# Three stages in one block: waits on counts in place of the barriers between stages

**Profile.** How to read it: one execution, slowest core, us unless ns; L and a number is a source line. 1 busy time by engine, 2 the same in 40 slices (tenths; PEclk the granted TensorE clock), 3 DMA queues, 4 the chain that set the end, 5 groups by cost and what they waited for, 6 DMA issues and landing times. The chain is left out here.

```text
span 1186.8 us, 32576 instructions
## 1 busy us (share of the span) xinstructions
PE 1092.2 (92%) x9444; PEld 937.5 (79%) x9444; DVE 966.9 (81%) x3001; ACT 827.6 (70%) x2606; POOL 676.1 (57%) x998
## 2 busy tenths in 40 slices
PE   5999999999999999799999999974189999999967
PEld 3777878887777877688888888863189999999954
DVE  3888888888888886278999999882789999999944
ACT  3677777777777776478888888852867777777731
POOL 4555565555555554236888888884625455455530
PEclk8999999999999999899999999975589999999979
DMA  6334443344334433365666666640844444444449
GB/s 214 146 145 164 165 164 145 145 157 151 145 145 161 169 140 104 108 148 154 166 162 166 165 173 168 171 116 28 318 125 125 126 123 125 125 122 127 119 182 386
DMA packets 182530, 183.57 MB, mean 155 GB/s; under 512 B 83925, under 2 KB 162343, under 8 KB 177112
## 3 DMA queue, kind: packets, MB, share of 16 engines
q1 hardware_dynamic: 168968, 154.33, 42.2%
q0 software_dynamic: 13392, 27.17, 6.7%
HBM read 73.06 MB, written 108.37 MB: 153 GB/s over the span
## 5 line engine op out<-in xcount | busy, mean ns | idle before, releaser
L1889 POOL DMA_INDIRECT expert_out<-e_y,e_target x144 | 138.6, 963 | 139.2 <-ACT e_y L1755 129.1
L693 POOL TENSOR_SCALAR p_p<-p_p,p_inv 128x256 f32<-128x256 f32 x384 | 193.9, 522 | 2.0
L479 ACT ACTIVATE p_p<-p_psS,p_negmax 128x256 f32<-128x256 f32 x384 | 176.6, 473 | 7.5 <-DVE p_negmax L579 7.3
L1455 POOL DMA_INDIRECT slot_rows<-l_row,l_sloti x128 | 147.0, 1149 | 31.8 <-issue 31.1
L579 DVE TENSOR_REDUCE p_negmax<-p_psS 128x2 f32<-128x512 f32 x192 | 123.0, 681 | 24.3 <-PE p_psS L384 24.3
L691 POOL TENSOR_TENSOR p_idle<-p_inv 128x1 f32<-128x1 f32 x64 | 12.4, 194 | 196.9 <-DVE p_inv L587 196.9
L400 PE MATMUL p_psT<-ident,p_p 128*128 128x128 f32 x768 | 109.5, 279 | 1.8 <-ACT p_pT L500 1.7
L500 ACT ACTIVATE p_pT<-p_psT 128x512 f32<-128x512 f32 x128 | 76.8, 600 | 44.6 <-PE p_psT L400 44.5
L400 PEld LDWEIGHTS p_psT<-ident,p_p 128*128 128x128 f32 x768 | 87.5, 142 | 20.2 <-issue 16.9
L1730 ACT ACTIVATE e_x_high<-e_psX 128x256 fp32r<-128x256 f32 x144 | 55.2, 383 | 61.4 <-PE e_psX L1653 59.0
L492 ACT ACTIVATE p_kT<-p_psA,p_bqk 128x512 f32<-128x512 f32 x64 | 43.7, 684 | 76.6 <-PE p_psA L320 76.5
(11 more groups left out here) (220 smaller groups left out, 3738.6 us busy)
## 6 DMA issues: line engine op xcount, KB each, us to landing
slot_rows<-p_blank SPq DMA_DIRECT2D x33, 1568.0 KB, 5.8
rel_scratch<-l_sq SPq DMA_DIRECT2D x64, 384.0 KB
e_row<-slot_rows SPq DMA_DIRECT2D x144, 96.0 KB, 2.0
l_bias<-rel_scratch SPq DMA_DIRECT2D x128, 96.0 KB
e_w<-expert_out SPq DMA_DIRECT2D x8, 1536.0 KB, 22.2
p_x<-in_xT SPq DMA_DIRECT2D x32, 256.0 KB, 2.9
p_x<-in_xT SPq DMA_DIRECT2D x64, 128.0 KB, 3.1
e_row<-slot_rows SPq DMA_DIRECT2D x144, 34.0 KB, 1.9
```

The lines of the kernel that those rows point to most:

```text
L479: last = nc.scalar.activation(p[:, b, j, :], psS[u][:, g, :], ACT.Exp, bias=negmax[:, b, j:j + 1], scale=1.0, accum_out=total[:, b, j:j + 1])
L693: last = nc.gpsimd.tensor_scalar(p[:, b, j, :], p[:, b, j, :], inv[:, b, j:j + 1], 1.0, ALU.mult, ALU.mult)
L1455: self.nc.gpsimd.indirect_dma_start(self.slots[:, :], bass.IndirectOffsetOnAxis(self.sloti[:, n, j:j + 1], 0), self.row[:, n % KEEP, j, :] ...
L1889: nc.gpsimd.indirect_dma_start(places[:, :], bass.IndirectOffsetOnAxis(target[:, k:k + 1], 0), y[:, k % 4, :], None).then_inc(s_sent[k % 4 ...
```

**Old kernel.**

| | before |
|---|---|
| median of three runs | 1191.46 us |
| the profiled execution: its time, its span | 1188.61 us, 1186.8 us |
| granted TensorE clock, mean | 0.948 |
| TensorE busy (matmul) | 1092.2 us, 92% |
| VectorE, ScalarE, GpSimd busy | 966.9, 827.6, 676.1 us |
| the chain that ended last, by engine | PE 23%, DMA 4%, DVE 1% |

**Computes.**

```python
def tok(x, ...):                       # stage 1: 16384 tokens in, 4096 out
    q, k, v = heads(x @ w_qkv.T + b_qkv)
    q = q.reshape(B, 12, 1, 4, 64, 16).max(axis=3)         # pooled queries
    attn = softmax(einsum('bhwqd,bhwkd->bhwqk', q * 16 ** -0.5, k))
    return merge(einsum('bhwqk,bhwkd->bhwqd', attn, v)) @ w_proj.T + b_proj

def attn(x, ...):                      # stage 2: 64 tokens of a sequence, relative positions
    scores = (einsum('bhqd,bhkd->bhqk', Q, K) + einsum('bhqd,qkd->bhqk', Q, rel_emb[rel_idx])) * scale
    return merge(einsum('bhqk,bhkd->bhqd', softmax(scores), V)) @ Wo + bo

def ffn(x, ...):                       # stage 3: 16 experts, 4 for each token
    t = rmsnorm(x) * scale
    vals, idx = top_k(t @ gate_w.T + gate_b, 4)
    w = softmax(vals) / 4
    y = swiglu(t @ w1[e] + b1[e]) @ w2[e] + b2[e]          # for the experts e in idx
    return x + 4 * sum_of(y * w)

h = tok(x)
h = h + attn(layernorm(h))
h = h + ffn(layernorm(h))
```

**Change tried.** One block holds all three stages. An engine that is done with its part of a stage goes on to the next, where it waits for the counts of five semaphores that say that stage 1 is done, or of two for stage 2. The semaphores live until the end of the kernel. The diff without its changes of indentation; `wait_first` stands likewise in the five programs of stage 2, `wait_second` in those of stage 3.

```diff
-def pool_attention(nc, hall, slots, biases, ident, hmask, lw, ew, a):
+def pool_attention(nc, sems, block, stages, hall, slots, biases, ident, hmask, lw, ew, a):
...
-        sem = lambda n: c.enter_context(nc.semaphore(n))
+        sem = lambda n: sems.enter_context(nc.semaphore(n))
...
-        s_blank = [sem(f"p_slots_blanked{n}") for n in range(2)]
+        s_blank = stages.blanked
...
-        s_h = sem("p_h_done")
+        s_h = stages.tokens
...
-        with nc.Block() as block:
...
-                for n in range(2):
-                    sp.wait_ge(s_blank[n], 16 * ((PIECES - n + 1) // 2))
...
 def local_attention(...):
...
-        s_slot = sem("l_slots_done")
-        s_entry = sem("l_entry_done")
+        s_slot = stages.places
+        s_entry = stages.entries
...
-        with nc.Block() as block:
...
             @block.tensor
             def _(pe):
+                stages.wait_first(pe)
                 pe.wait_ge(lw.loaded, lw.count)
...
+class Stages:
+    def __init__(self, nc, c, ew):
+        self.ew = ew
+        self.tokens = c.enter_context(nc.semaphore("p_h_done"))
+        self.blanked = [c.enter_context(nc.semaphore(f"p_slots_blanked{n}")) for n in range(2)]
+        self.places = c.enter_context(nc.semaphore("l_slots_done"))
+        self.entries = c.enter_context(nc.semaphore("l_entry_done"))
+
+    def wait_first(self, engine):
+        engine.wait_ge(self.tokens, NT)
+        engine.wait_ge(self.ew.biased, 16)
+        for n in range(2):
+            engine.wait_ge(self.blanked[n], 16 * ((PIECES - n + 1) // 2))
+
+    def wait_second(self, engine):
+        engine.wait_ge(self.places, NT)
+        engine.wait_ge(self.entries, NT)
...
 def experts(...):
...
-        with nc.Block() as block:
...
             @block.sync
             def _(sp):
+                stages.wait_second(sp)
...
-        with ExitStack() as e:
-            ew = ExpertInputs(nc, e, a)
+        ew = ExpertInputs(nc, c, a)
+        stages = Stages(nc, c, ew)
+        with nc.Block() as block:
...
-            experts(nc, hall, cum, slots, sr, places, biases, ident, ew, out)
+            experts(nc, c, block, stages, hall, cum, slots, sr, places, biases, ident, ew, out)
```

More of the change, by code:

```diff
@@ L718, in local_attention, with _, load, clear @@
-def local_attention(nc, hall, cum, slots, sr, ident, hmask, scratch, lw, ew):
+        @block.sync
+        def _(sp):
+            for dst, src in loads_qk:
+                sp.dma_start(dst, src).then_inc(s_wqk, 16)
+            def load(n):
+                wait(sp, s_xal, n - 1)
+                wait(sp, s_xbl, n - 1)
+                cols = slice(n * TOK, (n + 1) * TOK)
+                for dst, src in ((x[:, n % 2, 0, :], a["xT"][0:128, cols]),
+                                 (x[0:64, n % 2, 1, :], a["xT"][128:D, cols]),
+                                 (x[64:128, n % 2, 1, :], a["xT"][128:D, cols])):
+                    sp.dma_start(dst, src).then_inc(s_x[n % 2], 16)
+            load(0)
+            sp.dma_start(eb[:, :], a["b12"]).then_inc(s_eb, 16)
+            for dst, src in loads:
+                sp.dma_start(dst, src).then_inc(s_w, 16)
+            def clear(n):
+                sp.wait_ge(s_away, n + min(n, 1) + 2)
+                sp.dma_start(slots[n * BLANK:(n + 1) * BLANK, :].rearrange("(p s) w -> p s w", p=128),
+                             blank[:, n % 2, :, :]).then_inc(s_blank[n % 2], 16)
+            for n in range(1, NT):
+                load(n)
+                clear(n - 1)
+            for n in range(NT - 1, PIECES):
+                clear(n)
+            sp.wait_ge(lw.zeros, 1)
+            for dst, src in lw.loads:
+                sp.dma_start(dst, src).then_inc(lw.loaded, 16)
@@ new lines, in _, with project, project_q, project_k @@
+        @block.tensor
+        def _(pe):
+            pe.wait_ge(s_wl, 1)
+            def project(bank, n, m, done):
+                w = slice(m * 128, (m + 1) * 128)
+                parts = ((wqkh[:, 0, w], xah), (wqkh[:, 0, w], xal), (wqkl[:, 0, w], xah),
+                         (wqkh[:, 1, w], xbs), (wqkl[:, 1, w], xbs))
+                for m, (lhsT, rhs) in enumerate(parts):
+                    last = nc.tensor.matmul(psA[bank][:, :], lhsT, rhs[:, n % 2, :],
+                                            start=m == 0, stop=m == len(parts) - 1)
+                last.then_inc(done, 1)
+            def project_q(n):
+                if not here(n):
+                    return
+                pe.wait_ge(s_xa, n + 1)
+                pe.wait_ge(s_xal, n + 1)
+                pe.wait_ge(s_xbl, n + 1)
+                wait(pe, s_v, 4 * (n - 1) + nth_v[3])
+                project(0, n, 0, s_q)
+            def project_k(n):
+                if not here(n):
+                    return
+                wait(pe, s_v, 4 * n)
+                project(1, n, 1, s_k)
+            def project_kq(n):
+                if not here(n):
+                    return
+                pe.wait_ge(s_qmax, 2 * n + 1)
+                project(0, n, 2, s_k)
+            def project_v(n, t):
+                if not here(n):
+                    return
+                if n == 0 and t == 0:
+                    pe.wait_ge(s_wvl, 1)
+                if t == 0:
+                    pe.wait_ge(s_kT, 2 * n + 1)
+                elif t == 1:
+                    pe.wait_ge(s_qmax, 2 * n + 2)
+                elif t == 2:
+                    pe.wait_ge(s_v, 4 * n + nth_v[0])
+                else:
+                    pe.wait_ge(s_v, 4 * n + nth_v[1])
+                tok = slice(t * 128, (t + 1) * 128)
+                nc.tensor.matmul(psA[V_BANK[t]][:, 0:2 * D], xah[:, n % 2, tok], wvs[:, 0, :, :],
+                                 start=True, stop=False)
+                nc.tensor.matmul(psA[V_BANK[t]][:, 0:D], xal[:, n % 2, tok], wvs[:, 0, 0, :],
+                                 start=False, stop=False)
+                nc.tensor.matmul(psA[V_BANK[t]][:, 0:2 * D], xbs[:, n % 2, tok], wvs[:, 1, :, :],
+                                 start=False, stop=True).then_inc(s_vm, 1)
+            def score(n, b):
+                if not here(n):
+                    return
+                if b == 0:
+                    pe.wait_ge(s_kT, 2 * n + 2)
+                    pe.wait_ge(s_qpad, 2 * n + 2)
+                for g in range(G):
+                    for u in ((2, 0, 1), (0, 1, 2))[g]:
+                        if g == 0:
+                            if b == 0:
+                                wait(pe, s_ex, 6 * n - 3 + nth(1, u))
+                            else:
+                                pe.wait_ge(s_ex, 6 * n + nth(0, u))
+                        if g == 1 and u == 2:
+                            pe.wait_ge(s_s3, 2 * n + b + 1)
+                        j = pairs[u][g]
+                        m, part = j // 4, slice(j % 4 * PC, (j % 4 + 1) * PC)
+                        mm = nc.tensor.matmul(psS[u][:, g, :],
+                                              qpad[m][part, n % 2, b, :, :].rearrange("p h w -> p (h w)"),
+                                              kT[m][part, n % 2, b * N:(b + 1) * N], start=True, stop=True)
+                        if g == 1:
+                            mm.then_inc(s_s, 1)
+                        elif u == 2:
+                            mm.then_inc(s_s3, 1)
+            def transpose_p(n, b, u):
+                if not here(n):
+                    return
+                m = 3 * b + u
+                evicted, per, count = pT_by[(m - 2) % 6]
+                wait(pe, evicted, per * (n - 1 if m < 2 else n) + count)
+                pe.wait_ge(s_p, 6 * n + 3 * b + nth_p(b, u))
+                for q in range(4):
+                    last = nc.tensor.transpose(psT[m % 2][:, q, :],
+                                               p[:, b, 2 * u + q // 2, (q % 2) * 128:(q % 2 + 1) * 128],
+                                               ident[:, :])
+                last.then_inc(s_t, 1)
+            def weigh(n, b):
+                if not here(n):
+                    return
+                if b == 0:
+                    wait(pe, s_h, n)
+                for t in (2 * b, 2 * b + 1):
+                    pe.wait_ge(s_v, 4 * n + nth_v[t])
+                for u in range(3):
+                    done, per, count = pT_by[3 * b + u]
+                    pe.wait_ge(done, per * n + count)
+                for g in range(G):
+                    for kt in range(2):
+                        for j in range(g * PG, (g + 1) * PG):
+                            last = nc.tensor.matmul(
+                                psO[pair(j), (2 * g + b) * 128:(2 * g + b + 1) * 128],
+                                v[:, n % 2, 2 * b + kt, j * PC:(j + 1) * PC],
+                                pT[:, b, 2 * place[j] + kt, :], start=kt == 0, stop=kt == 1)
+                last.then_inc(s_pv, 1)
+            def project_out(n):
+                if not here(n):
+                    return
+                pe.wait_ge(s_oT, n + 1)
```

(262 more changed lines are left out.)

2028 lines of the change are left out of this document (822 added, 1206 removed).

**After the run.** The edit saved 0.92% of the run time.

| | before | after |
|---|---|---|
| median | 1189.33 us (9 runs, 1185.08 to 1191.83) | 1179.79 us (9 runs, 1174.98 to 1183.57) |
| the profiled execution: time, span | 1188.61, 1186.8 us | 1180.68, 1178.9 us |
| granted TensorE clock, mean | 0.948 | 0.951 |
| TensorE (matmul), VectorE, ScalarE, GpSimd busy | 1092.2, 966.9, 827.6, 676.1 us | 1093.5, 967.2, 828.0, 678.3 us |

The ratio of after to before is 0.9908, 95% interval [0.9891, 0.9924]: 0.9% faster, 10.9 us by the ratio and 9.5 us by the medians. (The median before has six runs more behind it here than the one told ahead of the change.) No engine does less work; what went is waiting.

The account below looks back on a forecast made before the run. The prediction saw nothing that computes as the bound, only what each stage end costs beyond the next stage's data. It summed 0.28 us (stage 1) and 9.4 us (stage 2) to 9.7 us, giving 1181 us, range 1174 to 1190.

Parts of the forecast that it names:

- The main cause: End of stage 2: GpSimd finishes its indirect stores before joining the barrier; without the barrier, loads and stores start some 9.4 us earlier.
- The end of stage 1: Barrier after the last token block is written: the new waits ask for that same count, so at most 0.28 us go.
- TensorE's first work behind the last 16 stores of rows: Start of stage 3, at 855.50 us: it waits for those stores to land, so the whole chain moves by some 9.4 us.
- the finishing that is left: End of the kernel: whatever finishing of GpSimd's stores remains falls there, where GpSimd has long been done; no size given.
- The rival: Middle of stage 3: clearing owed for 272 stores puts 23 us on the path, giving 1205 us; slower by over 1%, chance 0.08.

**Why the prediction came out, and where it did not.**

The forecast was 1181 us, 9.7 us below the time before: 0.28 us from the end of stage 1 and 9.4 from the end of stage 2. Measured were 1179.79 us and a ratio of 0.9908 [0.9891, 0.9924].

**The main cause held: the time fell because the stall at the end of stage 2 went, and that stall was GpSimd finishing its indirect stores ahead of the barrier.** The forecast read this from one row, GpSimd idle for 9.47 us and released by its own queue. With 56 of the 112 stores left out and the barrier kept, the stall was 4.90 us; with none, 0.31. With the barrier gone and a drain put back on GpSimd alone, GpSimd stood 9.45 us while SyncE went on after 0.08, and the gain of 0.9% fell to 0.4% (ratio 0.9962). Of the 0.4% that stay, some 4.5 us, the trace of that kernel shows 2.5 us in the tiles of stage 3, 0.5 ahead of the tiles and 0.2 at the end of stage 1; there only the other engines had been spared the wait for GpSimd. Removing the barrier of the end of stage 2 alone gave 1179.75 us, the time of the full change.

**The end of stage 1 held:** at most 0.28 us were to be had there, and the profile shows 0.23.

**The step failed that TensorE's first work behind the last 16 stores of rows, at 855.50 us, waits for them to land, and that the chain of stage 3 so moves as a whole.** That work was only the filling of spare columns of the banks that TensorE writes; the first tile came 9 us later, and the chain of waits of the kernel before, from 819 to 866 us, runs through the raw weights' loads and rounding (41.3% of the stretch for the loads), with the stores off it. The weights' leg did move by the stall's length (VectorE's first step on them came 13.8 us after the last entry of stage 2 before and 4.3 after), and the stores, whose landing came just 3.2 us earlier, became the new limit. The first tile came 7.5 us earlier after the last entry of stage 2, not 9.4.

Of the 9.4 us by which GpSimd goes on earlier, the stores' leg kept 3.2, and the other 6.2 went in three places, by about 2 us in each. GpSimd stood 2.17 us ahead of its first store instead of 0.30; so it did with the barrier at the end of stage 2 alone removed, and with GpSimd's drain put back it was 0.30 again. The 16 stores took 24.91 us from the first start to the last end instead of 22.85; the four other kernels profiled took 23.7 to 24.3, with that barrier or without, so these 2.1 us are not laid to the change, and their cause is open. And the rows landed 4.4 us after the last store was issued instead of 2.3: of six kernels profiled, it was 4.1 to 4.4 in the three without that barrier and 1.7 to 2.3 in the three with it. In that landing time, from 850 to 852 us, the DMA engines' share was 0.99 in the changed kernel, with the last weight loads under way; before, the last two weight loads were issued after the landing. In the three kernels without the barrier the last load but one was issued 0.8 to 2.4 us before the last store's end, in the three with it 0.9 to 2.5 us after. That these loads hold the stores up is read from this order and was not tried by itself. The Trainium skill's page "DMA: Bandwidth & Descriptors", section "Queues, rings and completion order", says that an engine takes turns between its queues packet by packet. The later landing at a share of 0.99 agrees with that.

**The step held, for most of it, that the finishing that is left falls at the end of the kernel, where GpSimd has long been done.** From the last result store to the end it was 43.52 us before and 43.45 after. At the 0.082 us that each store cost in the kernels with 112 and 56 of them, all 272 would take about 22 us to finish (an estimate), and that fits behind the last store. The 1.87 us more ahead of the first store came early, on the path; whether they are a part of that finishing, no run shows.

**A gain that was not in the sum made up for the shortfall.** The tiles took 2.5 us less from the first matmul to the last result store. Before, SyncE's row loads sat behind its last weight load for 3.8 us after the rows had landed, TensorE paused for 3.9 us, and the first tiles ran at 1.2 GHz until about 870 us; after, the loads went out within 0.6 us, and the clock stayed at 2.4 GHz from 859 us on. The first three tiles show all of it: 6.33 us before and 3.91 after, of which 0.30 was a wait for VectorE and the rest goes with the clock. With GpSimd's drain put back the tiles took 276.4 us, as after the change, and the three kernels with the barrier took 278.8 to 279.5: this gain does not need GpSimd to be free, as SyncE and ScalarE went on with the weights during its drain there, and the last weight load went out 36.4 us after the last entry instead of 38.6. So 9.7 us were forecast as 0.3 + 9.4, and the pieces were 0.2 + 7.5 + 2.5 + 0.1 = 10.3: two errors that nearly cancel, so that the number came so close is luck.

**The rival did not come: that the finishing which the barrier had forced would fall due in the middle of stage 3, for 23 us.** The result stores kept their mean of 963 ns and their 139.2 us of idle time.

**What to carry to other kernels.**

A barrier costs what its slowest engine owes there (here 0.31 us with no store owed, 4.90 with 56, 9.47 with 112): look for the engine whose own queue ends the wait, and count the indirect stores behind it. When a stall goes, ask which leg was last before it: follow the chain of waits to the first real work behind the barrier, as the first instruction that resumes may be off it. And a leg that starts earlier can meet other transfers and another clock, so its end can move by less or more than its start.

**What the runs showed of the hardware.**

GpSimd's drain took 0.082 us for each indirect store (of 128 rows) that it had issued, at 56 and at 112 alike, though the last of them had been issued some 10 us before (with 112) and 15 us before (with 56). The DMA share beside the drain was 0.00 in the kernel before, from 819 to 828.5 us, and 0.68 with the drain alone put back and the weight loads beside it; it took 9.47 and 9.45 us. Whether it goes by the store or by its rows, and what is finished in that time, no run here shows. The Trainium skill's page "Perfetto Trace Analysis", section "DMA Instruction — SWDGE (GPSIMD)", says that GpSimd's processors make such a transfer's descriptors and that the instruction's profiled end is the end of that making, not of the moving of data. The trace agrees, with 1.7 to 4.4 us from the last store's end to the landing.

Without the drain, the first store behind a plain transfer waited 2.17 us instead of 0.30, in both kernels without it; in the four with it, 0.30 to 0.31.
